# The causal mask in the pass for the row maxima of attention: by matmul, or by VectorE per head

## The chip, the cores and the metric

The kernel runs on one core of a Trainium2 chip. The metric is the device time of one execution in microseconds (us). TensorE multiplies matrices into PSUM (8 banks of 512 float32 columns per partition); VectorE, ScalarE and GpSimd work on tiles of 128 partitions; SyncE issues DMAs. Each engine works through its own list of instructions in order, and semaphores hold one engine until another has come far enough.

## The reference

32 images are cut into 1024 patches and embedded to 64 features; with a class token that is 1025 tokens per image. Three blocks follow, each added to its input: a state-space mixer, causal attention with 4 heads over 2 key and value heads, and a mixture of 8 experts of which 2 are used. Cut to what matters here:

```python
scores = jnp.einsum('bhtd,bhsd->bhts', q, k) / jnp.sqrt(jnp.float32(HD))
causal = jnp.tril(jnp.ones((Tx, Tx), dtype=bool))
scores = jnp.where(causal[None, None], scores, jnp.float32(-1e+30))
att = jax.nn.softmax(scores, axis=-1)
y = jnp.einsum('bhts,bhsd->bhtd', att, v).transpose(0, 2, 1, 3).reshape(Bx, Tx, Cx)
```

The softmax needs, for each query and head, the largest allowed score before it can take exponentials.

## The kernel before

The program has three stages one after the other: `mix`, `attend` (its products for the maxima run from 423.8 to 1878.0 us of the span) and the experts. The change lies in `attend`.

Per image `attend` does this. The normalised input is loaded from another tile (`load_hn`, a_hn<-a_pair_hn, L967), turned into queries and keys by six products (`turn`, L1387) that VectorE multiplies with cosine and sine tables; GpSimd splits the result into three bf16 parts; SyncE writes these to DRAM and reads them back twelve times into a_split (`lay_out`, L987 and L994). Then come two passes over the scores. The first finds each query's largest score, as `score_for_max` (TensorE, L1429) and `take_max` (VectorE, L1295 to L1302). Its 41 items per image (`MAX_ITEMS`) each fill one of two PSUM banks: for query tile t of 128 queries, keys 0 to 128(t + 1), cut at 512 keys. A full item is one head with 512 keys; where only 128 or 256 keys are left, four or two heads share a bank. TensorE may fill a bank when VectorE has taken the item two places back (`max_taken`). The second pass computes the scores again with the maximum subtracted (`score`, L1446), ScalarE takes exponentials (L1150), GpSimd clears what lies above the diagonal (L1053), and TensorE weighs the values (L1467).

The causal mask of the first pass is put on items whose keys end at the diagonal, in two ways. Where the item is one head (384 or 512 columns), VectorE adds the mask `causal` while it takes the maximum, in one instruction (L1295: CUSTOM_DVE_ANT_0 in the profile, with a DVE_READ_ACCUMULATOR2_ANT that writes the result). Where heads share a bank, TensorE adds the mask by a product of the identity and a bf16 mask tile behind each head's scores (L1432, 128 columns), and VectorE takes all the heads' maxima by one reduction (L1298). These shared items are tile 0 and the second part of tile 4 (four heads, 128 columns each), and two items each of tile 1 and of the second part of tile 5 (two heads, 256 columns each): six of the 41, with 16 heads between them.

Every second image its pair is prepared: two loads (`load_pair`, L947 and L948, 513 KB each), an affine step, an add, means and variances on TensorE, logarithms and exponentials, two products on GpSimd (`apply`), and then the two images' `load_hn`.

The order of all this is not written out. `attention_plan` simulates the five engines with a cost and an order number per task (`attention_tasks`) and writes down each engine's list; a cost that changes in one task can move any other task. In that table an item of the first pass costs TensorE 0.06 more for each mask, and costs VectorE 0.08 plus 0.00104 per column.

## Time and profile before

| what | value |
|---|---|
| median of 3 runs | 3423.09 us (3421.29 to 3445.23) |
| the profiled execution | 3399.14 us |
| its span, first to last instruction | 3397.4 us |
| TensorE busy | 3019.4 us, 16831 matmuls |
| VectorE busy | 2361.6 us, 4418 instructions |
| ScalarE, GpSimd busy | 1794.7 us, 1004.7 us |

The profiled execution lies under the fastest of the timed runs, so sums over its trace are set against its own time. The views used are: the page with its shares; stretches of the span with each engine's busy time and the clock granted to TensorE; one line's instructions with what they waited for and who waited for them; waits by who waited for whom; and instructions in order of time. Matmuls are pipelined, so a matmul's duration is longer than what it keeps the engine from the next one.

### The profile page before, as it was taken

The page shows a single profiled execution, that of the slowest core. Times are in us where ns is not written, and L with a number is a line of the kernel's source. Part 1 is how long each engine was busy: PE and PEld are TensorE (multiplying, and loading weights), DVE is VectorE, ACT ScalarE, POOL GpSimd, SP SyncE. Part 2 cuts the span into 40 slices and gives each one's busy share as a digit, 9 for nine tenths or more (in the row PEclk, how much of TensorE's full clock was granted, in tenths as well). Part 3 has the DMA queues.
Part 4 walks back from the last instruction along what each step waited for, and adds up shares of the span by engine and source line. Part 5 has one row for each costly group of instructions (what it writes and reads, how often), then busy time and mean ns, then how long its engine had stood idle before and what let it go on. Part 6 is the DMA issues. An engine that isn't in the chain of part 4 may idle for free. (4 is left out here: it accounts for less than half of the span.)

```text
span 3397.4 us, 48544 instructions
## 1 busy us (share of the span) xinstructions
PE 3019.4 (89%) x16831; PEld 1255.4 (37%) x16831; DVE 2361.6 (70%) x4418; ACT 1794.7 (53%) x2758; POOL 1004.7 (30%) x1115
## 2 busy tenths in 40 slices
PE   6883599999899999999999589999999999999998
PEld 2331234434444344444444233333333333333333
DVE  3897277877787788788877366666666666666665
ACT  4661225555455565556645455555555555555554
POOL 0000244444444454544442112222222222212221
PEclk7996569989899899999998789999999999999999
DMA  3213334323443344444332100000000000000000
GB/s 119 91 61 98 80 74 87 66 67 80 87 88 79 72 81 87 88 87 88 69 60 36 29 19 26 25 25 25 25 25 25 23 24 20 25 26 25 25 25 13
DMA packets 79201, 185.08 MB, mean 54 GB/s; under 512 B 23248, under 2 KB 23248, under 8 KB 78832
## 3 DMA queue, kind: packets, MB, share of 16 engines
q1 hardware_dynamic: 78384, 179.49, 22.9%
q8 instruction: 137, 2.24, 0.3%
q10 hardware_dynamic: 576, 2.49, 0.3%
q14 instruction: 104, 0.85, 0.1%
HBM read 93.40 MB, written 71.21 MB: 48 GB/s over the span
## 5 line engine op out<-in xcount | busy, mean ns | idle before, releaser
L1150 ACT ACTIVATE a_probs<-psum 128x516 f32<-128x516 f32 (+5 forms) x1152 | 658.7, 599 | 523.4 <-PE psum L1446 494.7
L1746 ACT ACTIVATE e_gate<-psum,unscale 128x512 f32<-128x512 f32 (+2 forms) x712 | 486.2, 686 | 606.5 <-PE psum L1988 596.7
L1988 PE MATMUL psum<-e_halves,w 128*128 128x512 f16 (+2 forms) x2846 | 729.7, 382 | 18.8 <-ACT e_gate L1746 18.8
L1881 DVE SCALAR_TENSOR_TENSOR e_hidden<-psum,unscale,e_gate 128x512 f32<-128x512 f32 (+2 forms) x711 | 528.0, 744 | 263.2 <-PE psum L1988 196.3
L1298 DVE TENSOR_REDUCE a_maxima<-psum 128x1 f32<-128x512 f32 (+2 forms) x704 | 463.2, 683 | 138.3 <-PE psum L1429 79.4
L1429 PE MATMUL psum<-a_split 96*128 96x512 bf16 (+3 forms) x1536 | 503.4, 355 | 30.1 <-DVE a_maxima L1298 11.4
L1446 PE MATMUL psum<-a_split 99*128 99x258 bf16 (+5 forms) x2304 | 463.9, 285 | 24.3 <-ACT a_probs L1150 20.2
L1988 PEld LDWEIGHTS psum<-e_halves,w 128*128 128x128 f16 (+2 forms) x2846 | 288.2, 107 | 502.2 <-issue 217.7
L1998 PE MATMUL psum<-e_hidden,late 128*64 128x512 f32 (+1 forms) x1048 | 346.3, 632 | 63.3 <-DVE e_hidden L1881 62.8
L1053 POOL TENSOR_SCALAR_AFFINE_SELECT a_probs<-a_probs 128x256 f32<-128x256 f32 x512 | 204.2, 407 | 601.4 <-ACT a_probs L1150 597.0
L1295 DVE CUSTOM_DVE_ANT_0 a_allowed<-psum,a_causal 128x384 f32<-128x384 f32 (+1 forms) x512 | 303.8, 616 | 96.1 <-PE psum L1429 94.4
L1467 PE MATMUL psum<-a_probs,a_values 128*32 128x258 f32 (+4 forms) x4608 | 338.1, 407 | 0.0
L1709 POOL TENSOR_TENSOR e_added<-e_added,e_weighed 128x512 f32<-128x512 f32 x128 | 177.0, 1383 | 481.5 <-DVE e_weighed L1891 481.5
L1891 DVE TENSOR_TENSOR e_weighed<-psum,e_spread 128x512 f32<-128x512 f32 x258 | 177.9, 690 | 144.8 <-PE psum L2006 74.8
L1446 PEld LDWEIGHTS psum<-a_split 99*128 99x128 bf16 (+1 forms) x2304 | 194.3, 100 | 225.7 <-ACT a_probs L1150 101.4
L1709 POOL TENSOR_TENSOR e_added<-e_weighed 128x512 f32<-128x512 f32 x64 | 81.2, 1269 | 662.5 <-DVE e_weighed L1891 662.5
L1429 PEld LDWEIGHTS psum<-a_split 96*128 96x128 bf16 x1536 | 153.2, 101 | 319.5 <-DVE a_maxima L1298 132.6
L1387 PE MATMUL psum<-a_hn,late 64*96 64x342 f32 x384 | 178.3, 548 | 56.0 <-DMA a_hn<-a_pair_hn 48.2
L2002 PE MATMUL psum<-e_hidden,late 126*128 126x512 f32 (+1 forms) x392 | 207.6, 611 | 2.5 <-DVE e_hidden L1881 2.5
L1467 PEld LDWEIGHTS psum<-a_probs,a_values 128*32 128x32 f32 x4608 | 122.0, 112 | 157.5 <-issue 115.4
L1752 ACT ACTIVATE e_spread<-psum 128x512 f32<-128x512 f32 x258 | 153.9, 597 | 1.0
L1998 PEld LDWEIGHTS psum<-e_hidden,late 128*64 128x64 f32 x1048 | 70.9, 139 | 186.3 <-DVE e_hidden L1881 139.1
(236 smaller groups left out, 3652.5 us busy)
## 6 DMA issues: line engine op xcount, KB each, us to landing
a_split<-scratch_parts SPq DMA_DIRECT2D x192, 128.2 KB, 4.6
scratch_parts<-a_parts SPq DMA_DIRECT2D x32, 577.1 KB, 3.7
a_split<-scratch_parts SPq DMA_DIRECT2D x192, 64.1 KB, 4.9
e_x<-scratch_x SPq DMA_DIRECT2D x17, 513.0 KB, 4.5
e_h<-scratch_h SPq DMA_DIRECT2D x17, 513.0 KB, 5.3
scratch_h<-h SPq DMA_DIRECT2D x16, 513.0 KB, 4.4
scratch_mixed<-o SPq DMA_DIRECT2D x16, 513.0 KB, 4.4
a_pair_h<-scratch_h SPq DMA_DIRECT2D x16, 513.0 KB, 5.1
```

The lines of the kernel that those rows point to most:

```text
L1150: act.activation(pr[(2 * at + half) % RING][0:keys, :, 0:n], psum[0:keys, b:b + 2, 0:n], ACT.Exp, scale=HD ** -0.5).then_inc(exps, 1)
L1295: dve.tensor_tensor_reduce(allowed[at % 2][:, 0:n], got[:, 0:n], causal[:, 512 - n:512], 1.0, -3e38, ALU.add, ALU.max, mx[:, part, col:col ...
L1298: dve.tensor_reduce(mx[:, part, col:col + (heads - 1) * TILES + 1:TILES], got[:, 0:heads * n].rearrange("p (h n) -> p h n", h=heads), AX_X ...
L1429: ins = pe.matmul(to[:, a * n:(a + 1) * n], x[0:SPLIT, h + a, P * tile:P * (tile + 1)], x[0:SPLIT, NH + (h + a) // 2, first:first + n], st ...
L1446: ins = pe.matmul(bank[b][0:keys, 0:n], x[0:BIASED, NH + half, P * j:P * j + keys], x[0:BIASED, 2 * half + a, first:first + n], start=True ...
L1467: ins = pe.matmul(summed[32 * h:32 * (h + 1), first - lo:hi - lo], v[m % 2][:, j, h // 2, :], pr[(at + h // 2) % RING][:, h % 2, 0:n], sta ...
L1709: pool.tensor_tensor(added[f][:, :], (weighed[0] if p == 1 else added[f])[:, :], weighed[p][:, :], ALU.add).then_inc(adds, 1)
L1746: act.activation(gate[y % GATE_RING][0:held, :], bank[A_BANKS[y % 2]][0:held, :], ACT.Silu, scale=chip.unscale[0:held, 0:1]).then_inc(gate ...
L1881: dve.scalar_tensor_tensor(hidden[i][0:held, :], bank[B_BANKS[y % 2]][0:held, :], chip.unscale[0:held, 1:2], gate[y % GATE_RING][0:held, : ...
L1988: ins = pe.matmul(to[0:held, :], weights[:, at:at + held], cut(halves[slot][b], c), start=part == 0, stop=part == 1)
L1998: return pe.matmul(to[D * half:D * (half + 1)], w2(e // 2, FULL, half), h[e], start=start, stop=stop)
L2002: return pe.matmul(to, w2(PAIRS + q, held), h[NE + j][0:held], start=start, stop=stop)
```

## The change

Every item whose keys end at the diagonal now gets its mask from VectorE, whether heads share the bank or not: one masked reduction per head, each into its own column of the maxima, and the semaphore is raised by the last. TensorE's identity products are gone. The planner's costs follow: no mask on TensorE, and 0.08 per head on VectorE.

```diff
-def diagonal_alone(q):
+def on_diagonal(q):
-    tile, _, heads, first, n, _ = MAX_ITEMS[q]
-    return tile < TILES and heads == 1 and first + n == P * (tile + 1)
+    tile, _, _, first, n, _ = MAX_ITEMS[q]
+    return tile < TILES and first + n == P * (tile + 1)
...
-            masks = 0 if diagonal_alone(q) or q >= N_MAX - 3 else heads
-            task("pe", ("max", m, q), 0.03 + cols * 0.00042 + 0.06 * masks, order, ("layout", m, 0),
+            task("pe", ("max", m, q), 0.03 + cols * 0.00042, order, ("layout", m, 0),
-            task("dve", ("take", m, q), 0.08 + cols * 0.00104, order, ("max", m, q), back("take", m, q, N_MAX, 1))
+            task("dve", ("take", m, q), 0.08 * (heads if on_diagonal(q) else 1) + cols * 0.00104, order, ("max", m, q), back("take", m, q, N_MAX, 1))
...
-                if diagonal_alone(q):
-                    dve.tensor_tensor_reduce(allowed[at % 2][:, 0:n], got[:, 0:n], causal[:, 512 - n:512], 1.0, -3e38,
-                                             ALU.add, ALU.max, mx[:, part, col:col + 1]).then_inc(max_taken, 1)
+                if on_diagonal(q):
+                    for a in range(heads):
+                        cols, to = slice(a * n, (a + 1) * n), col + a * TILES
+                        ins = dve.tensor_tensor_reduce(allowed[at % 2][:, cols], got[:, cols], causal[:, 512 - n:512],
+                                                       1.0, -3e38, ALU.add, ALU.max, mx[:, part, to:to + 1])
+                    ins.then_inc(max_taken, 1)
...
-                    masked = first + n == P * (tile + 1) and not diagonal_alone(q)
                     for a in range(heads):
                         ins = pe.matmul(to[:, a * n:(a + 1) * n], x[0:SPLIT, h + a, P * tile:P * (tile + 1)],
-                                        x[0:SPLIT, NH + (h + a) // 2, first:first + n], start=True, stop=not masked)
-                        if masked:
-                            ins = pe.matmul(to[:, (a + 1) * n - P:(a + 1) * n], chip.ident16[:, :],
-                                            chip.mask_q16[:, :], start=False, stop=True)
+                                        x[0:SPLIT, NH + (h + a) // 2, first:first + n], start=True, stop=True)
```

How it moves instructions is seen at three places. The first is TensorE's list at the first item of an image in the middle of the stage (image 10): products for the maxima (L1429), masks (L1432), scores (L1446), and the output product of another image (L1409). Before:

```order
L1429 MATMUL psum<-a_split 128x128
L1432 MATMUL psum<-mask_q,ident 128x128
L1429 MATMUL psum<-a_split 128x128
L1432 MATMUL psum<-mask_q,ident 128x128
L1429 MATMUL psum<-a_split 128x128
L1432 MATMUL psum<-mask_q,ident 128x128
L1429 MATMUL psum<-a_split 128x128
L1432 MATMUL psum<-mask_q,ident 128x128
L1409 MATMUL psum<-a_y,late 64x384
L1446 MATMUL psum<-a_split 128x258 x2
L1429 MATMUL psum<-a_split 128x256
L1432 MATMUL psum<-mask_q,ident 128x128
```

The same place of the changed kernel (the same calls, under other line numbers: L1430 for L1429, L1444 for L1446, L1411 for L1409, L1465 for L1467):

```order
L1430 MATMUL psum<-a_split 128x128 x4
L1444 MATMUL psum<-a_split 128x258 x2
L1411 MATMUL psum<-a_y,late 64x384
L1430 MATMUL psum<-a_split 128x256 x2
L1444 MATMUL psum<-a_split 128x258 x2
L1465 MATMUL psum<-a_probs,a_values 32x258 x8
L1430 MATMUL psum<-a_split 128x256 x2
```

The masks are gone, and the output product and a pair of scores have changed places. The second place is VectorE's list there; before, it reads the shift's reduction, one reduction of four heads, the residual of an earlier image, and two reductions of two heads:

```order
L1309 TENSOR_REDUCE a_shift<-a_maxima 128x33
L1298 TENSOR_REDUCE a_maxima<-psum 128x4
L1334 TENSOR_TENSOR a_x<-a_z,psum 64x384
L1298 TENSOR_REDUCE a_maxima<-psum 128x2 x2
L1295 ISA a_allowed,a_maxima<-psum,a_causal 128x384
```

In the changed kernel (ISA is the masked reduction, and the row behind it the read of its accumulator):

```order
L1311 TENSOR_REDUCE a_shift<-a_maxima 128x33
L1296 ISA a_allowed,a_maxima<-psum,a_causal 128x128
L1296 ISA a_maxima 128x1
L1296 ISA a_allowed,a_maxima<-psum,a_causal 128x128
L1296 ISA a_maxima 128x1
L1296 ISA a_allowed,a_maxima<-psum,a_causal 128x128
L1296 ISA a_maxima 128x1
L1296 ISA a_allowed,a_maxima<-psum,a_causal 128x128
L1296 ISA a_maxima 128x1
L1336 TENSOR_TENSOR a_x<-a_z,psum 64x384
L1296 ISA a_allowed,a_maxima<-psum,a_causal 128x256
L1296 ISA a_maxima 128x1
```

One instruction for four heads has become four with four reads. The third place is SyncE's list around the load of the normalised input of image 14, the first of pair 7. Before, the loads of the next pair's h and mixed input stand ahead of the write of the parts and their twelve reads (L994, of which ten are left out here between the two pieces), and a_hn2 comes after the stores and a_z1:

```order
L960 DMA scratch_z<-a_pair_z 128x1026
L947 DMA a_pair_h<-scratch_h 128x1026
L948 DMA a_pair_xc<-scratch_mixed 128x1026
L987 DMA scratch_parts<-a_parts 96x3078
L994 DMA a_split0<-scratch_parts 16x4x1026
```

```order
L994 DMA a_split0<-scratch_parts 16x2x1026
L1012 DMA scratch_x2<-a_x2 64x1026
L1014 DMA scratch_x2<-a_x2 64x1
L974 DMA a_z1<-scratch_z 64x1026
L967 DMA a_hn2<-a_pair_hn 64x1026
```

In the changed kernel (the same calls, each one line number lower):

```order
L993 DMA a_split0<-scratch_parts 16x2x1026
L1011 DMA scratch_x2<-a_x2 64x1026
L1013 DMA scratch_x2<-a_x2 64x1
L973 DMA a_z1<-scratch_z 64x1026
L946 DMA a_pair_h<-scratch_h 128x1026
L947 DMA a_pair_xc<-scratch_mixed 128x1026
L966 DMA a_hn2<-a_pair_hn 64x1026
```

The pair's two loads now stand directly ahead of a_hn2. In the whole list a load of a_hn stands directly behind such a pair of loads 7 times before and 15 times in the changed kernel.

## Rows read from the trace of the kernel before

**Rows 1.** The page, busy us, share of the span and instructions of each engine.

```profile
PE 3019.4 (89%) x16831; PEld 1255.4 (37%) x16831; DVE 2361.6 (70%) x4418; ACT 1794.7 (53%) x2758; POOL 1004.7 (30%) x1115
```

**Rows 2.** Stretches: length, busy PE, PEld, DVE, ACT, POOL, PEclk, DMA share, GB/s.

```profile
560.00:920.00 360.00, 333.65 (x2514) 150.39 (x2511) 274.52 (x615) 198.23 (x346) 165.19 (x209) 0.91 0.39 80
920.00:1650.00 730.00, 692.36 (x5400) 315.87 (x5399) 584.11 (x1321) 426.73 (x741) 355.02 (x442) 0.95 0.41 83
```

**Rows 3.** Line L1309: durations ns min/median/max, first and last start.

```profile
L1309 DVE TENSOR_REDUCE a_shift<-a_maxima x32: 266/269/273, 462.2 to 1880.4; 128x33 f32<-128x99 f32 x32
```

**Rows 4.** Line L1429: TensorE idle before it, us and times, by releaser.

```profile
  DVE a_maxima L1298: 144.1, 322
  DVE a_maxima L1295: 105.8, 240
```

**Rows 5.** Waits of TensorE (total us, times, longest): 560 to 920, then 920 to 1650.

```profile
PE psum L1387 <- DMA a_hn<-a_pair_hn: 14.1, 4, 6.3
PE psum L1387 <- DMA a_hn<-a_pair_hn: 10.9, 9, 3.9
```

**Rows 6.** Line L1432, the masks: its products, and who waited for them.

```profile
L1432 PE MATMUL psum<-mask_q,ident x512: 219/219/314, 423.9 to 1863.7; 128*128 128x128 bf16 x171
...
  DVE a_maxima L1298: 52.5, 60
```

**Rows 7.** Timeline of TensorE (start, us): masks at full, then at half clock.

```profile
1007.62 0.22 PE L1432 MATMUL psum<-mask_q,ident 128*128 128x128 bf16 x1
1007.68 0.27 PE L1429 MATMUL psum<-a_split 96*128 96x256 bf16 x1
...
1001.54 0.31 PE L1432 MATMUL psum<-mask_q,ident 128*128 128x128 bf16 x1
1001.65 0.31 PE L1429 MATMUL psum<-a_split 96*128 96x128 bf16 x1
```

**Rows 8.** Timeline of VectorE: reductions and masked reductions one behind the other.

```profile
457.39 0.68 DVE L1298 TENSOR_REDUCE a_maxima<-psum 128x1 f32<-128x512 f32 x1
457.99 0.68 DVE L1295 CUSTOM_DVE_ANT_0 a_allowed<-psum,a_causal 128x512 f32<-128x512 f32 x1
...
458.60 0.69 DVE L1295 CUSTOM_DVE_ANT_0 a_allowed<-psum,a_causal 128x512 f32<-128x512 f32 x1
...
1015.76 0.54 DVE L1295 CUSTOM_DVE_ANT_0 a_allowed<-psum,a_causal 128x384 f32<-128x384 f32 x1
...
1016.24 0.55 DVE L1295 CUSTOM_DVE_ANT_0 a_allowed<-psum,a_causal 128x384 f32<-128x384 f32 x1
```

**Rows 9.** Groups by line and form on VectorE: count, busy us, mean ns, idle before.

```profile
L1295 DVE CUSTOM_DVE_ANT_0 a_allowed<-psum,a_causal 128x512 f32<-128x512 f32 x256 | 169.1, 682 | 39.7 <-PE psum L1429 38.9
L1295 DVE CUSTOM_DVE_ANT_0 a_allowed<-psum,a_causal 128x384 f32<-128x384 f32 x256 | 135.4, 551 | 56.4 <-PE psum L1429 55.5
L1298 DVE TENSOR_REDUCE a_maxima<-psum 128x4 f32<-128x512 f32 x64 | 44.3, 692 | 35.5 <-PE psum L1432 33.0
L1295 DVE DVE_READ_ACCUMULATOR2_ANT a_maxima<- 128x1 f32 x512 | 41.6, 81 | 0.0
```

**Rows 10.** Timeline of SyncE, then TensorE: a_hn for pair 6.

```profile
866.31 0.53 SPq L947 DMA_DIRECT2D a_pair_h<-scratch_h  x1
...
867.41 0.48 SPq L967 DMA_DIRECT2D a_hn<-a_pair_hn  x1
...
876.18 1.42 PE L1387 MATMUL psum<-a_hn,late 64*96 64x342 f32 x2 [6.30 <-DMA a_hn<-a_pair_hn]
```

**Rows 11.** The same for pair 7, with the next pair's loads sent earlier.

```profile
947.82 0.91 SPq L947 DMA_DIRECT2D a_pair_h<-scratch_h  x1
...
963.48 1.74 SPq L967 DMA_DIRECT2D a_hn<-a_pair_hn  x1
...
971.07 0.78 PE L1387 MATMUL psum<-a_hn,late 64*96 64x342 f32 x2 [0.17 <-DMA a_hn<-a_pair_hn]
```

**Rows 12.** Stretch of 10 us behind the wait of 6.3 us; columns as in rows 2.

```profile
876.20:886.20 10.00, 9.86 (x36) 3.04 (x37) 4.75 (x11) 2.82 (x5) 3.72 (x5) 0.54 0.01 2
```

## The prediction

> **What bounds the kernel now.** I read the page first: TensorE is busy 89% of the span, VectorE 70% [rows 1]. A busy share is a mean over stages, and the change lies in attention alone, so next comes the view of stretches: in both stretches of attention TensorE is busy 93 to 95% and VectorE 76 to 80%, at a granted clock of 0.91 and 0.95 [rows 2]. The work repeats per image. The reduction that closes an image's maxima (L1309) starts 32 times from 462.2 to 1880.4 us [rows 3], so an image takes 1418.2 / 31 = 45.7 us and a pair 91.5. TensorE is the bound there, but not freely: before its products for the maxima (L1429) it sat idle 322 and 240 times until VectorE had taken an earlier item [rows 4], 562 waits among 41 x 32 = 1312 items, 43%. The two engines hand two PSUM banks to and fro, and either can hold up the other. TensorE has a third kind of stop: the load of a new image's normalised input (a_hn), on which its turned products (L1387) wait [rows 5].
>
> **TensorE: removed products.** 512 identity products go, 16 per image [rows 6]. Their row says 219 ns each, but that is latency of a pipelined product; what it occupies is the distance to the next start. At full clock a mask starts at 1007.62 and its successor at 1007.68, 0.06 us; at half clock the distance is 0.11 us [rows 7]. At a clock of 0.93, between the two of [rows 2], some 14% of the time is at half clock, so one costs 0.86 x 0.06 + 0.14 x 0.11 = 0.067 us, and 512 of them 34 us. Bounds: nothing, if each saved piece only brings the next wait closer; 34 us, if all reaches the end. I take 33, near the whole, because TensorE is busy 93 to 95% there.
>
> **VectorE: four or two instructions for one.** The six affected items of an image are two of four heads with 128 columns and four of two heads with 256. One reduction over 512 columns goes from each; a masked reduction per head comes, with a read of its accumulator. Durations mislead here too: the next instruction starts before the last has ended. From start to start a reduction takes 0.60 us (457.39 to 457.99), a masked one over 512 columns 0.61 (457.99 to 458.60), one over 384 columns 0.48 (1015.76 to 1016.24), the accumulator's read included [rows 8]. That is 0.13 us per 128 columns, so I estimate 0.22 us for 128 and 0.35 for 256. An item of four heads grows from 0.60 to 0.88, one of two heads from 0.60 to 0.70: 2 x 0.28 + 4 x 0.10 = 0.96 us per image, 31 us in all. The far bound is that nothing overlaps: 682 and 551 ns for 512 and 384 columns give 289 and 420 for 128 and 256, with 81 for the read; against 692 ns (I use it for both forms) that is 2 x (4 x 370 - 692) + 4 x (2 x 501 - 692) = 2.8 us per image, 90 us [rows 9]. I take 31, since the pairs of [rows 8] are the same instruction back to back.
>
> The Trainium skill speaks against the change here: its page "VectorE: DVE Perf Modes", section "The TRN2 errata — SBUF-src ops pay a fixed extra latency per instruction", gives every VectorE instruction that reads PSUM a fixed 120 cycles at 0.96 GHz beside one per element, and asks for few, long ones. By it 128 columns would be an estimated 258 ns, 256 would be 392 and the reduction over 512 658; the trace has 0.60 for that last one, so it disagrees and the trace decides. By the page VectorE would gain 40 us instead of 31, and the part passed on below would be 12 instead of 9.
>
> How much of the 31 us reaches TensorE? Where VectorE waits for the masks now, 60 of the 192 affected items [rows 6], the items come earlier by four or two masks (0.24 or 0.12 us), which pays for the 0.28 or 0.10. Of the other 69%, 43% meet a TensorE that waits for the item: 31 x 0.69 x 0.43 = 9 us. Nothing and 31 are the bounds; the count of waits is the row nearest to it. What covers the rest is VectorE's 20 to 24% of idle time; without this cover all 31 would count.
>
> **Moved instructions.** The planner's numbers move most of attention's order. Most of it is a matter of one place, and I cost it at nothing: the maxima stay interleaved with the scores, one item to a score. The preparation of a pair comes later with its loads, some passes on GpSimd and ScalarE; these are busy 49 and 58% in the second stretch [rows 2] and have room, so I cost that at nothing too, and if it had none, it would show in the same wait for a_hn. One move I can price. On SyncE's queue the loads of a pair's h and mixed input (513 KB each, L947 and L948) stand directly ahead of a load of a_hn 7 times before and 15 times now; the eight new places are the first images of pairs 7 to 14. The trace shows both arrangements. At 866.31 the pair's loads are issued and a_hn at 867.41; TensorE starts on it at 876.18, after 8.8 us [rows 10]. At 963.48, with the pair's loads sent before the layout, it is issued and TensorE starts at 971.07, after 7.6 us [rows 11]. The two issues cost another 1.1 us, so a_hn comes some 2.3 us later. The waits agree: in 560 to 920 us, which holds pairs 3 to 6, the four waits for a_hn sum to 14.1 us, 3.5 each; in 920 to 1650, which holds pairs 7 to 14, all such waits sum to 10.9, 1.4 per pair [rows 5]. Eight pairs at 2.1 to 2.4 us more: +17 to 19 us; I take 18. Bounds: 0, if the new order also lets TensorE come later to these products; and 8 x (6.3 - 1.4) = 39, if all wait as long as the longest.
>
> The clock follows these stops: in the 10 us behind the longest it reads 0.54 [rows 12]. Over the two stretches it is 0.91 and 0.95, so pairs 7 to 14 at the lower one would lose 0.04 x 91.5 = 3.7 us each, 29 in all; the other bound is 0, as not every dip is made by such a stop. I take 10: the extra wait is about a third of the longest, and a third of the 4.6 us lost behind that, 1.5, comes to 12 in eight pairs, less a little where TensorE would have waited anyway.
>
> **Sum.** -33 + 9 + 18 + 10 = +4 us. The profiled execution took 3399.14 us, 1.7 more than its span, and would become 3403. The median of the runs shown, 3423.09, lies 24 us above it (they reach from 3421 to 3445), so I predict 3427. A change of less than 1%, 34 us, is about what a measurement of this kernel cannot tell from none.
>
> **Rivals.** (A) The forecast: the saving is real, and the order hands it back. Chance 0.38; by itself 3410 to 3445.
> (B) The saving comes through. The eight loads come later, but TensorE comes to them later as well, so no new stops: -33 + 9 = -24, 3399. For it: only the queue's order is known, not when it will be issued. Against it: in pairs 7 to 14 there are nine waits for a_hn already, so a later landing finds little slack [rows 5]. Chance 0.25.
> (C) Slower: the stops get long enough to leave the clock at half for the whole stretch behind them. Place: a_hn for the first images of pairs 7 to 14. Price: if they wait 4.9 us, halfway from the mean of pairs 3 to 6 to their longest, the wait adds 8 x (4.9 - 1.4) = 28 and the clock, 0.54 for 10 us, 8 x 4.6 = 37: -33 + 9 + 28 + 37 = +41, 3464. It decides from about +7 us per pair, where the 24 us of saving are spent and another 34 are lost. For it: the masks gone, TensorE arrives at the wait sooner while the load does not come sooner. Against it: the mean of pairs 3 to 6 is 3.5, not 4.9. Chance 0.22.
> (D) The new order suits the chip better than the old one: the waits of [rows 5], 25 us, vanish with the saving intact: -24 - 25 = -49, 3374. Against it: the pair's loads are ahead of a_hn more often. Chance 0.15.
> That the masks stay or that VectorE's work is not done is excluded by the order of the built program, where both are seen.
>
> **The numbers.** The likeliest case gives 3427. The range 3390 to 3470 takes in A, B, most of C with its 3464 and leaves out D and the far end of C, about 2 in 10. The bounds of full overlap on VectorE, 90 instead of 31, would add at most 0.69 x 0.43 x 59 = 18 us and stay inside it. Faster by over 1% (under 3389) is D and a little of B: 0.17. Slower by over 1% (over 3457) is C and the end of A: 0.23. Within 1%: 0.60.
>
> **What would show it.** In the changed kernel's profile: no products of the mask's line; masked reductions over 128 and 256 columns, 256 of each, about 0.22 and 0.35 us from start to start; TensorE's waits for VectorE before L1429's products a few us longer in total; waits for a_hn of 3 us or so at nearly every pair, 25 us more or less becoming 43, with the clock of 920 to 1650 us nearer 0.91 than 0.95. The prediction is wrong in its main step if these waits stay at 25 us or fewer, and wrong in its first if the time per image, in pairs whose waits are alike, does not fall by about 0.7 us.

## Result and profile after

The changed kernel takes 3493.65 us (median of 4 runs, 3486.68 to 3495.07) beside 3431.76 us of the kernel before on the same chip: a ratio of 1.0195, interval 1.0154 to 1.0235. It is slower by 1.95%, outside the range of 3390 to 3470 us. The profiled executions stand 94 us apart (3493.07 and 3399.14). The medians of the kernel before differ between sessions (3409 to 3432), so below every kernel is given as a ratio to its own session's runs of the kernel before; one per cent is 34 us. The changed kernel ran only on that chip, four times beside four runs of the kernel before, so what another kernel gives back of its 1.95% is known to some 0.5%, 17 us, by the two intervals.

The page's busy line of the changed kernel answers to [rows 1]:

```profile
PE 3071.5 (88%) x16319; PEld 1238.5 (35%) x16319; DVE 2406.9 (69%) x5250; ACT 1797.6 (51%) x2758; POOL 1005.6 (29%) x1115
```

512 matmuls are gone and 832 VectorE instructions have come, but TensorE is busy 52 us longer. Stretches of the changed kernel (length, busy time and count of PE, PEld, DVE, ACT, POOL, then PEclk, DMA share, GB/s): the two of [rows 2], and the whole stage from the first to the last reduction of L1311 (L1309 before):

```profile
560.00:920.00 360.00, 331.09 (x2303) 140.86 (x2302) 273.50 (x781) 191.91 (x334) 160.03 (x200) 0.88 0.37 77
920.00:1650.00 730.00, 671.00 (x4600) 284.35 (x4602) 549.48 (x1559) 385.59 (x665) 318.60 (x398) 0.87 0.36 74
461.00:1976.30 1515.30, 1397.40 (x9767) 590.56 (x9767) 1158.68 (x3321) 806.06 (x1401) 652.34 (x836) 0.88 0.35 71
```

The same whole stage of the kernel before:

```profile
462.20:1880.40 1418.20, 1339.83 (x10271) 603.39 (x10275) 1114.40 (x2513) 803.89 (x1404) 651.42 (x836) 0.93 0.38 76
```

The granted clock was 0.91 and 0.95 in the two stretches and is 0.88 and 0.87. The whole stage is 97 us longer; what lies ahead of it and behind it differs by 3 us. The line of the shift's reduction answers to [rows 3], 48.9 us per image where it was 45.7:

```profile
L1311 DVE TENSOR_REDUCE a_shift<-a_maxima x32: 246/270/271, 461.0 to 1976.3; 128x33 f32<-128x99 f32 x32
```

Waits of TensorE in the changed kernel (total us, times, longest), which answer to [rows 5]: for a_hn in 560 to 920 us, then the larger ones of 920 to 1650 us.

```profile
PE psum L1389 <- DMA a_hn<-a_pair_hn: 10.7, 5, 5.3
```

```profile
PE psum L1389 <- DMA a_hn<-a_pair_hn: 21.0, 9, 4.8
PE psum L1444 <- ACT a_probs L1149: 9.2, 26, 0.6
PE psum L1430 <- DVE a_maxima L1296: 8.5, 27, 0.5
PE psum L1430 <- DVE a_maxima L1300: 8.2, 14, 1.4
PE psum L1430 <- DVE a_maxima L1304: 5.9, 4, 1.8
```

The waits for a_hn sum to 31.7 us; they were 25.0, and 43 were forecast. Three rows of the kernel before in 920 to 1650 us show that the waits of the maxima's products for VectorE grew more, from 10.0 to 22.6 us:

```profile
PE psum L1429 <- DVE a_maxima L1298: 5.1, 8, 1.2
PE psum L1429 <- DVE a_maxima L1295: 4.3, 15, 0.6
...
PE psum L1429 <- DVE a_maxima L1302: 0.6, 2, 0.4
```

**Where the time went.** TensorE's granted clock has two levels, full and half. A microsecond at half clock does the work of half a microsecond at full clock, so a stage splits into what half clock loses (half of the time there, summed over the clock records) and the rest. TensorE also idles in that time, so this is the most that the lower clock can have cost. The kernel before was 198 us at half clock: 99 lost, and 1418 - 99 = 1319 us are left, which is also 1418.2 x (1 - 0.93) = 99 from the row above. The changed kernel was 375 us there: 187 lost, 1328 left. By this split 88 of the 97 us go with the clock and 9 with the rest. Those 9 are a saving and stops: 512 products at 0.06 us are 31 us less, and TensorE's idle time between the two reductions grew from 78 to 118 us (length less busy time in the two rows above), of which 28 us are waits for VectorE's maxima and 8 us waits for a_hn. The profile does not yet say why the clock fell.

VectorE's new instructions cost what was forecast. Its timeline at the head of an image, and its groups by form (count, busy us, mean ns, idle before):

```profile
1006.27 0.29 DVE L1296 CUSTOM_DVE_ANT_0 a_allowed<-psum,a_causal 128x128 f32<-128x128 f32 x1
1006.49 0.08 DVE L1296 DVE_READ_ACCUMULATOR2_ANT a_maxima<- 128x1 f32 x1
1006.49 0.29 DVE L1296 CUSTOM_DVE_ANT_0 a_allowed<-psum,a_causal 128x128 f32<-128x128 f32 x1
...
1007.85 0.42 DVE L1296 CUSTOM_DVE_ANT_0 a_allowed<-psum,a_causal 128x256 f32<-128x256 f32 x1
1008.20 0.08 DVE L1296 DVE_READ_ACCUMULATOR2_ANT a_maxima<- 128x1 f32 x1
1008.20 0.42 DVE L1296 CUSTOM_DVE_ANT_0 a_allowed<-psum,a_causal 128x256 f32<-128x256 f32 x1
```

```profile
L1296 DVE CUSTOM_DVE_ANT_0 a_allowed<-psum,a_causal 128x256 f32<-128x256 f32 x256 | 96.2, 419 | 35.0 <-PE psum L1430 34.6
L1296 DVE CUSTOM_DVE_ANT_0 a_allowed<-psum,a_causal 128x128 f32<-128x128 f32 x256 | 59.1, 286 | 25.8 <-PE psum L1430 24.4
```

From start to start 128 columns take 0.22 us and 256 take 0.35; the durations, 286 and 419 ns, would have overstated them as those of [rows 9] did.

### The profile page after: what moved, and what is told of

Read it like the earlier page. It is cut to its first block and busy times, and to the rows that moved or that the text cites. A ratio compares the mean times of both kernels' runs of the same rounds, so it can differ in the third digit from the quotient of the medians.

```text
span 3491.3 us, 48352 instructions
## 1 busy us (share of the span) xinstructions
PE 3071.5 (88%) x16319; PEld 1238.5 (35%) x16319; DVE 2406.9 (69%) x5250; ACT 1797.6 (51%) x2758; POOL 1005.6 (29%) x1115
## 5 line engine op out<-in xcount | busy, mean ns | idle before, releaser
L1296 DVE CUSTOM_DVE_ANT_0 a_allowed<-psum,a_causal 128x128 f32<-128x128 f32 (+3 forms) x1024 | 456.8, 485 | 179.7 <-PE psum L1430 176.4
L1430 PE MATMUL psum<-a_split 96*128 96x512 bf16 (+3 forms) x1536 | 505.7, 371 | 53.8 <-DVE a_maxima L1296 19.9
L1444 PE MATMUL psum<-a_split 99*128 99x258 bf16 (+5 forms) x2304 | 474.9, 294 | 31.7 <-ACT a_probs L1149 23.9
L1300 DVE TENSOR_REDUCE a_maxima<-psum 128x1 f32<-128x512 f32 x512 | 338.1, 682 | 83.0 <-PE psum L1430 76.6
L1465 PE MATMUL psum<-a_probs,a_values 128*32 128x258 f32 (+4 forms) x4608 | 355.6, 425 | 0.0
L1444 PEld LDWEIGHTS psum<-a_split 99*128 99x128 bf16 (+1 forms) x2304 | 198.6, 103 | 254.2 <-ACT a_probs L1149 122.9
L1430 PEld LDWEIGHTS psum<-a_split 96*128 96x128 bf16 x1536 | 145.0, 104 | 375.4 <-DVE a_maxima L1296 147.3
L1389 PE MATMUL psum<-a_hn,late 64*96 64x342 f32 x384 | 191.4, 585 | 64.7 <-DMA a_hn<-a_pair_hn 57.8
L1465 PEld LDWEIGHTS psum<-a_probs,a_values 128*32 128x32 f32 x4608 | 125.7, 116 | 166.8 <-issue 121.1
```

Source lines behind the costliest of these rows:

```text
L1296: ins = dve.tensor_tensor_reduce(allowed[at % 2][:, cols], got[:, cols], causal[:, 512 - n:512], 1.0, -3e38, ALU.add, ALU.max, mx[:, part, ...
L1300: dve.tensor_reduce(mx[:, part, col:col + (heads - 1) * TILES + 1:TILES], got[:, 0:heads * n].rearrange("p (h n) -> p h n", h=heads), AX_X ...
L1430: ins = pe.matmul(to[:, a * n:(a + 1) * n], x[0:SPLIT, h + a, P * tile:P * (tile + 1)], x[0:SPLIT, NH + (h + a) // 2, first:first + n], st ...
L1444: ins = pe.matmul(bank[b][0:keys, 0:n], x[0:BIASED, NH + half, P * j:P * j + keys], x[0:BIASED, 2 * half + a, first:first + n], start=True ...
L1465: ins = pe.matmul(summed[32 * h:32 * (h + 1), first - lo:hi - lo], v[m % 2][:, j, h // 2, :], pr[(at + h // 2) % RING][:, h % 2, 0:n], sta ...
```

## Experiments

The order of all engines comes from the planner's costs, so the edit and the order can be parted. All eighteen kernels, with the stage from the first to the last shift reduction in the profiled run (us), its time at half clock, and what is left without half of that:

| kernel | ratio to before (interval) | stage | half clock | rest |
|---|---|---|---|---|
| before | 1 | 1418 | 198 | 1319 |
| changed | 1.0195 (1.0154 to 1.0235) | 1515 | 375 | 1328 |
| e1 edit, old order | 0.9989 (0.9969 to 1.0010) | 1443 | 279 | 1304 |
| e2 new order, no edit | 1.0224 (1.0200 to 1.0248) | 1505 | 342 | 1335 |
| e3 change, pairs at -5.3 | 1.0078 (1.0040 to 1.0116) | 1453 | 313 | 1296 |
| e4 change, a_hn first | 1.0136 (1.0108 to 1.0163) | 1477 | 330 | 1312 |
| e5 old order, both masks | 1.0011 (0.9999 to 1.0023) | 1437 | 238 | 1318 |
| e6 old order, no masks | 0.9969 (0.9948 to 0.9991) | 1419 | 239 | 1300 |
| e7 change, no multiply | 1.0167 (1.0141 to 1.0193) | 1495 | 368 | 1311 |
| e8 before, no multiply | 0.9951 (0.9932 to 0.9971) | 1413 | 218 | 1304 |
| e9 change, waits filled | 1.0189 (1.0143 to 1.0236) | 1493 | 241 | 1372 |
| e10 e1, pairs at -4.5 | 0.9985 (0.9957 to 1.0013) | 1422 | 236 | 1304 |
| e11 e1, a_hn first | 0.9946 (0.9920 to 0.9972) | 1432 | 264 | 1301 |
| e12 change, pairs at -4.5 | 0.9959 (0.9933 to 0.9985) | 1412 | 213 | 1305 |
| e13 change, no wait for a_hn | 1.0084 (1.0054 to 1.0114) | 1482 | 341 | 1311 |
| e14 before, no wait for a_hn | 0.9945 (0.9926 to 0.9965) | 1410 | 201 | 1310 |
| e15 e3, no wait for a_hn | 1.0023 (1.0003 to 1.0043) | 1433 | 270 | 1298 |
| e16 e12, a_hn first | 0.9966 (0.9948 to 0.9984) | 1429 | 247 | 1305 |

Apart from e9, the last column spans 39 us and the stage 105 us; half of the half-clock time spans 88. A profile is one execution and the ratio comes from others, so single rows can differ by some 20 us. The profile of the kernel before is a quick one: its granted clock is 0.923 over the span, where its runs of the four later sessions have 0.917 to 0.919 in the mean.

The same split can be made over all runs, as each has its span and its mean granted clock: span times (1 - clock) is lost, the remainder is the rest. In the mean of its session e2 loses 53 us more to the clock than the kernel before and has 22 us more of the rest; e13 beside e14 has 42 and 7. The changed kernel loses 348 us, the kernel before 277 to 282 in the later sessions. Where an order is slow here, most of the difference, not all of it, goes with the clock.

**The edit and the order.** e1 has the changed instructions with the old costs, so that every list keeps its old order (the diff is against the changed kernel); e2 has the old instructions with the new costs, by the same lines the other way round in the kernel before.

```diff
...
+            masks = 0 if diagonal_alone(q) or q >= N_MAX - 3 else heads
...
-            task("pe", ("max", m, q), 0.03 + cols * 0.00042, order, ("layout", m, 0),
+            task("pe", ("max", m, q), 0.03 + cols * 0.00042 + 0.06 * masks, order, ("layout", m, 0),
...
-            task("dve", ("take", m, q), 0.08 * (heads if on_diagonal(q) else 1) + cols * 0.00104, order, ("max", m, q), back("take", m, q, N_MAX, 1))
+            task("dve", ("take", m, q), 0.08 + cols * 0.00104, order, ("max", m, q), back("take", m, q, N_MAX, 1))
```

> The changed kernel's instructions, with the planner's costs of the kernel before, so that all five engines' lists stand in the old order. Theory O (the order costs the time, the edit itself saves some): about 24 us under the kernel before, near 3405, the clock of the attention stage at 0.93 or more. Rival V (VectorE's additional instructions cost the time): as slow as the changed kernel, near 3490.

> The kernel before, its identity products and all, with the planner's costs of the changed kernel, so that all lists stand in the new order. Theory O: slower than the changed kernel by the masks it still has, some 24 us: near 3515, with image times that alternate between 45 and 55 us. Rival V: about the kernel before, 3430.

The stage of e2:

```profile
463.40:1968.70 1505.30, 1409.07 (x10263) 621.89 (x10263) 1134.84 (x2513) 807.90 (x1401) 651.99 (x836) 0.89 0.35 71
```

All 512 masks are there (10263 matmuls), the old reductions too, and the clock reads 0.89 where the same instructions in the old order had 0.93. The order alone costs 2.24%, 76 us; the edit alone -0.1%, nothing that can be told from none. The whole loss is the order's. Theory O had the place right and its sizes wrong: e1 was to lie 24 us under the kernel before, at a clock of 0.93, and came out even with it at 0.90; e2 was to lie 24 us over the changed kernel and stands level with it (1.0224 and 1.0195).

The new order does not need longer waits for a_hn to be slow. From 480 to 1750 us TensorE waits for it, in e2 and then in the kernel before:

```profile
PE psum L1392 <- DMA a_hn<-a_pair_hn: 24.2, 12, 3.3
```

```profile
PE psum L1387 <- DMA a_hn<-a_pair_hn: 28.1, 15, 6.3
```

**The edit in its two halves.** e5 is e1 with the identity products kept, so VectorE's new work comes and TensorE's saving does not. e6 is the kernel before without the identity products and with its reductions as they were. The diff is that of e5 against e1; e6 takes the same lines out of the kernel before.

```diff
+                    masked = first + n == P * (tile + 1) and not diagonal_alone(q)
...
-                                        x[0:SPLIT, NH + (h + a) // 2, first:first + n], start=True, stop=True)
+                                        x[0:SPLIT, NH + (h + a) // 2, first:first + n], start=True, stop=not masked)
+                        if masked:
+                            ins = pe.matmul(to[:, (a + 1) * n - P:(a + 1) * n], chip.ident16[:, :],
+                                            chip.mask_q16[:, :], start=False, stop=True)
```

> Old order, VectorE's masked reductions, and the 512 identity products kept on TensorE as well, which change nothing in the maxima. The edit in the old order came out even with the kernel before. Theory B (a balance: TensorE saves some 30 us and VectorE's work gives as much back): this kernel has the cost without the saving and lies 25 to 35 us over the kernel before. Theory K (the saving on TensorE is given back by the clock, and VectorE's work is covered): within 10 us of the kernel before, with a clock in the attention stage above that of the edit in the old order (0.90).

> The kernel before without the identity products and without any other mask in those six items (the maxima then also cover keys above the diagonal), VectorE's six reductions as before, old order. Theory B: the whole saving shows, 25 to 34 us under the kernel before. Theory K: less than 12 us under it, with a lower clock in the attention stage than before (0.94).

VectorE's work costs 0.11% on top of the kernel before (4 us, interval 0 to 8) and, in e1, 0.20% on top of e6 (7 us); 9 were forecast. The saving is worth 0.31% (11 us; by the interval 3 to 18) and 0.22% beside e5 (7 us), not 33. That is what theory K expected of e5 (within 10 us) and, just, of e6 (less than 12), and not theory B. The stage of e6:

```profile
460.20:1879.50 1419.30, 1334.88 (x9775) 572.03 (x9779) 1112.84 (x2514) 802.55 (x1404) 651.67 (x836) 0.92 0.37 76
```

About 500 products fewer, and 1419 us as in the profile of the kernel before: without the clock's loss it would be 19 us shorter (1300 beside 1319), and 41 us more at half clock take 20 back. But that profile of the kernel before is the quick one. Over all runs of the session e6 has 18 us less of the rest and loses 5 us more to the clock (standard error 4); e1 beside e5 has 17 us less and loses 12 more (standard error 5, from two sessions). So some 18 of the 31 us of products came off the work, and the clock gave back a part of that, which these runs do not fix.

**Stops for a_hn: earlier pairs, or a_hn first.** e3 lets the planner prepare each pair an image earlier. e4 changes SyncE's list in 15 places (its expectation says 14): the load of a_hn ahead of the next pair's two loads.

```diff
-        at = 2 * q - 4.3
+        at = 2 * q - 5.3
```

```diff
+    sp = plan["sp"]
+    for i in range(len(sp) - 1):
+        if sp[i][0] == "load_pair" and sp[i + 1][0] == "load_hn" and sp[i + 1][1] == 2 * sp[i][1] - 2:
+            sp[i], sp[i + 1] = sp[i + 1], sp[i]
```

> The changed kernel with the order number of a pair's preparation one image earlier (5.3 for 4.3). The logarithms of a pair then stand 1.06 images ahead of the first turned product at every pair, where the changed kernel has 0.56 to 0.61. Theory O, in the form that the late preparation costs the time: waits for a_hn near 0, time per pair near 90 us, about 3400. Rival (the time is lost in VectorE's work or in collisions that have nothing to do with the pair's preparation): within 20 us of the changed kernel, 3475 to 3495.

> The changed kernel with each load of a_hn for a pair's first image put ahead of the next pair's two loads on SyncE's queue, 14 places. By the term of the prediction (a_hn lands 2.3 us later behind them): waits for a_hn fall by 14 x 2 = 28 us to below 10, and the clock dips behind them go; 40 us faster than the changed kernel or more, near 3450. Rival (the place in the queue is not what makes the long images long): less than 15 us.

Waits of TensorE for a_hn from 480 to 1750 us: the changed kernel, then e3, then e4.

```profile
PE psum L1389 <- DMA a_hn<-a_pair_hn: 34.4, 16, 5.3
```

```profile
PE psum L1389 <- DMA a_hn<-a_pair_hn: 10.8, 11, 2.3
```

```profile
PE psum L1393 <- DMA a_hn<-a_pair_hn: 11.6, 9, 2.8
```

Both take 23 us of waits away. e4 gives back 0.6% of the 1.95% (20 us) and e3 1.2% (40 us). With the same waits left they still stand 20 us apart, so these stops cannot be the whole price. Neither run met an expectation: e3, at 3439 us, lies between theory O's 3400 and the rival's 3475 to 3495, and e4 between the 40 us or more of the one and the less than 15 of the other.

**A VectorE instruction held up by GpSimd.** In the long images of the changed kernel VectorE was late in a place of its own. GpSimd's row, then VectorE's:

```profile
976.64 2.37 POOL L1088 TENSOR_TENSOR a_parts<-a_by_cos,a_by_sin 96x1026 bf16<-96x1026 f32 x1
```

```profile
976.84 2.58 DVE L1323 TENSOR_TENSOR a_by_query<-a_by_query,a_den_recip 128x384 f32<-128x384 f32 x1
```

and TensorE behind it:

```profile
980.67 0.39 PE L1430 MATMUL psum<-a_split 96*128 96x512 bf16 x1 [1.35 <-DVE a_maxima L1300]
```

The multiply takes 0.56 us at its median, 2.58 here. e7 and e8 leave this multiplication (by the softmax's reciprocal sums) out of the changed kernel and of the kernel before:

```diff
-                dve.tensor_tensor(cells, cells, ratio.unsqueeze(2).to_broadcast([P, w // 32, 32]), ALU.mult)\
-                   .then_inc(scaled, 1)
-                dve.wait_ge(scaled, START + n + 1)
```

> The changed kernel without VectorE's multiplication by the reciprocal of the softmax's sums (its output is left unnormalised). In the changed kernel that instruction took up to 2.6 us where GpSimd was at work on SBUF, against 0.56 alone, 38 us in all beyond its own time, 15 more than in the kernel before. Theory S (these collisions are a large part of the new order's price): against the next run, which does the same to the kernel before, the difference shrinks from 77 us to 40 or less. Rival (they are not): it stays at 65 or more.

> The kernel before without the same multiplication. It loses 51 us of VectorE's work and 24 us of collisions. If VectorE held nothing up it stays within 10 us of the kernel before; if its late turns hold TensorE up, 20 to 50 us faster.

Between the two lie 2.16% (74 us), as much as between e2 and the kernel before: the rival's 65 or more, and not theory S's 40 or less. The hold-ups are real and are not the price. (e8 by itself is 17 us faster than the kernel before, between its two expectations.)

e7 shows one thing more. TensorE's waits in it from 480 to 1750 us:

```profile
PE psum L1386 <- DMA a_hn<-a_pair_hn: 54.9, 16, 7.0
...
PE psum L1427 <- DVE a_maxima L1296: 12.0, 38, 0.5
PE psum L1427 <- DVE a_maxima L1300: 2.3, 8, 0.4
```

The waits for the maxima, 43 us in the changed kernel and 20 in the kernel before, are down to 14, those for a_hn are up from 34 to 55, and the price of the order is the same. With one kind of stop shortened, another grew.

**Stops filled with work.** e9 puts eight products of constants ahead of the wait for a_hn at the first image of 13 pairs.

```diff
+                if c == 0 and m % 2 == 0 and m >= 6:
+                    for _ in range(8):
+                        pe.matmul(shared[:, 0:THIRD], chip.const(C_MEAN), chip.const(C_COS, THIRD), start=True, stop=True)
```

> The changed kernel with eight products of constants on TensorE (their result is overwritten) ahead of the wait for a_hn of each first image from pair 3 on, 13 places: an estimated 8 x 0.29 = 2.3 us each, from the distance of the same kind of product of 128 rows and 342 columns, where the waits are 2.4 us in the mean. Theory K (the price of a stop is mostly the lower clock behind it): the clock of the attention stage rises from 0.88 and the kernel is 20 us or more faster than the changed one, below 3475. Rival (the stop itself is the price, the low clock only goes with it): the products take up time where a wait is short, and the kernel is the same or 5 to 15 us slower.

One filled place (the eight products are sixteen records), and the stage:

```profile
973.64 4.76 PE L1389 MATMUL psum<-consts 128*128 128x342 f32 x16
978.33 0.81 PE L1392 MATMUL psum<-a_hn,late 64*96 64x342 f32 x2
```

```profile
456.10:1948.90 1492.80, 1402.84 (x9975) 614.35 (x9975) 1156.57 (x3320) 805.67 (x1401) 653.54 (x836) 0.92 0.35 72
```

The waits for a_hn fall to under 1 us and the clock rises to 0.92. But each of the 13 fills takes 4.8 to 4.9 us, 62 in all and twice what was estimated, where 35 us of waits had stood, and the rest column grew by 44 us. The expected gain of 20 us or more did not come: what was given to the clock was paid in fill. The fill was too long to part stop from clock.

**Other leads of the pairs.** e10 and e12 set the pair's plan time to -4.5, with the old costs and with the change's own; e11 is e1 with e4's swap, which acts in 7 places.

```diff
-        at = 2 * q - 4.3
+        at = 2 * q - 4.5
```

> The changed kernel's instructions in an order made with the old costs and a pair's order number of 4.5 for 4.3: the logarithms then stand 0.75 to 0.94 images ahead of the first turned product at every pair, and a pair's loads stand ahead of a_hn in 2 places. Theory O (late preparation of the pair costs the time): at or under the edit in the old order, 3385 to 3410. Rival (the old order was good by chance in other ways): 3425 or more.

> The changed kernel's instructions in the old order, with a_hn put ahead of the next pair's loads in the 7 places where it stands directly behind them. In the changed kernel that was worth 30 us in 14 places. Theory O: 10 to 15 us faster than the edit in the old order, near 3395, which would beat both kernels. Rival: no difference over 5 us.

> The changed kernel with its own costs and a pair's order number of 4.5 for 4.3: the preparation 0.97 to 1.06 images ahead at pairs 4 to 15 (0.72 at pair 3), two places with a pair's loads ahead of a_hn. Against the run with 5.3 (1.06 at every pair, three places) it differs by little in that respect and by much in the rest of the order. Theory O: near that run, 3415 to 3440. Rival (the rest of the order decides): anything from 3400 to 3480, with the waits for a_hn below 15 us all the same.

The stage of e12:

```profile
463.10:1875.20 1412.10, 1332.30 (x9761) 570.17 (x9761) 1130.60 (x3316) 797.45 (x1395) 651.04 (x836) 0.92 0.38 76
```

One digit in one line of the table turns the change's order from 2% slower into 0.4% faster than the kernel before, with the clock back at 0.92. In the plan, the distance from a pair's logarithms on ScalarE to its first turned product is 0.56 to 0.61 images at pairs 3 to 15 of the changed kernel, 0.53 to 1.08 before, and 0.97 to 1.06 in e12 from pair 4 on (0.72 at pair 3). e3 has about the same lead as e12 and is 40 us slower, so the lead is not the whole of it. e12, at 3401 us, lies under theory O's 3415 to 3440, as the rival allowed; e10 and e11 fell where theory O had them. From 480 to 1750 us TensorE waits longer for ScalarE's exponentials in e12 than in the changed kernel (26.2 us beside 15.8) and much less for VectorE's maxima (12 beside 43). e11 and e12 are faster than the kernel before by 0.5% and 0.4%, and so faster than both.

**The wait taken away by other data.** In e13, e14 and e15 the turned products read a constant table instead of a_hn. All transfers stay. e16 joins e12 and e4.

```diff
-                if c == 0:
-                    pe.wait_ge(hn_loaded[m % HN_RING], START + (m // HN_RING + 1) * 16)
-                          hn[m % HN_RING][0:D, third * THIRD:(third + 1) * THIRD], start=True, stop=True)\
+                          chip.const(C_COS + third * THIRD, THIRD)[0:D, :], start=True, stop=True)\
```

> The changed kernel whose turned products read a constant table of the same shape instead of a_hn, so they never wait for its load; all transfers and all other work stay (queries and keys are then not those of the input). It is read against the kernel before with the same edit. Theory W, the price of the new order is the stops for a_hn and the clock that dips behind them: the stage's time at half clock falls from 375 to under 250 us, and the gap to the other kernel is under 20 us (0.6%). Rival S, the stops cost only their own length (36 us here against 28): both kernels lose about that, and the gap stays near 60 us (1.8%). Rival R, the rest of the order (what is interleaved with what) carries the price: this kernel loses under 36 us and the gap stays at 45 us or more.

> The kernel before with the same edit (turned products read a constant table, no wait for a_hn). Theory W: it loses its 28 us of waits and part of its 198 us at half clock, 0.985 to 0.992 of the kernel before. Rival S: 28 us, 0.992. Rival R: at most 28 us, as TensorE only meets the next wait sooner, 0.992 to 1.0.

> The changed kernel with pairs planned at -5.3 and, as in the two others, no wait for a_hn. With the waits it came to 1.0078 of the kernel before at 12.9 us of such waits. Theory W: no waits are left to tell the orders apart, so it comes within 10 us of the changed kernel without waits. Rival R: it stays 20 us or more apart from that.

> The changed kernel with pairs planned at -4.5 (0.9959 of the kernel before by itself) and a_hn's load put ahead of the pair's loads on SyncE. Theory W: where stops for a_hn are left they shorten, as they did with the change's instructions in the old order (0.9989 to 0.9946); 0.991 to 0.995. Rival R: nothing left to gain, 0.995 to 0.998.

The stages of e13 and of e14:

```profile
452.50:1934.10 1481.60, 1384.30 (x9767) 584.40 (x9767) 1157.97 (x3320) 805.02 (x1401) 653.34 (x836) 0.88 0.36 73
```

```profile
449.50:1859.90 1410.40, 1345.33 (x10271) 603.18 (x10275) 1115.67 (x2513) 803.53 (x1404) 652.25 (x836) 0.93 0.38 76
```

Without the stop the new order still runs at 0.88, the old at 0.93. The change gives back 1.1% (38 us), the kernel before 0.55% (19 us); 1.39%, 47 us, stay between them. That is what theory R expected (45 or more) and neither W (under 20) nor S (near 60); W's half-clock time of under 250 us came out at 341. The change's loss of 38 us is a little over R's bound of 36, by less than the intervals can tell. e14 fell in R's range, e15 stays 21 us from e13 (19 by the medians, where R asked for 20) and e16 finds nothing left, as R had it.

What holds TensorE up once a_hn does not, from 480 to 1750 us, in e13:

```profile
PE psum L1442 <- ACT a_probs L1149: 31.9, 56, 2.8
PE psum L1428 <- DVE a_maxima L1296: 16.7, 53, 0.5
PE psum L1428 <- DVE a_maxima L1300: 14.3, 25, 1.4
```

and in e14:

```profile
PE psum L1444 <- ACT a_probs L1150: 18.7, 41, 2.1
PE psum L1427 <- DVE a_maxima L1298: 9.8, 18, 1.4
...
PE psum L1427 <- DVE a_maxima L1295: 6.0, 23, 0.6
```

Without the wait for a_hn, TensorE stops more often in the new order for ScalarE's exponentials and for VectorE's maxima, many short waits in place of one. With it, the waits for the exponentials hardly differ (15.8 us in the changed kernel, 14.1 before). Both kernels without a_hn's waits have the same rest (1311 and 1310 us) and differ by 140 us at half clock.

## Why the prediction was wrong

**What bounds the kernel.** TensorE is the bound, as was read. But the stage's length followed its clock more than its count of products, and the sum treated the clock as a consequence of one stop.

**TensorE's removed products, -33.** This term was mis-sized: 11 and 7 us in the two pairs of kernels that part it. The price per product stood (0.06 us at full clock); the step that failed was to pass 33 of 34 us to the end. In e6 some 18 us of work did go, about 6 of the 31 in full-clock products turned into idle time (78.4 to 84.4 us in the profiles), and the clock took a part back. The lower bound, nothing, was the nearer one. By the prediction's own sign this step was wrong: 11 us are 0.3 us per image, where 0.7 were asked for.

**VectorE's new work, +31, of which 9 reach TensorE.** The pitches came out as estimated, 0.22 and 0.35 us. The part passed on was 4 and 7 us. That 9 came near it is luck, as the 43% were misread: [rows 4] counts weight loads and products together. Its two lines sum to 250 us, where TensorE's idle time in the whole stage is 78. For the products alone the same two lines are

```profile
  DVE a_maxima L1298: 11.4, 27
  DVE a_maxima L1295: 9.1, 29
```

These are 56 waits among 1312 items, 4%, and by them the sum would have been 31 x 0.69 x 0.04, 1 us. The Trainium skill, "VectorE: DVE Perf Modes", section "The TRN2 errata — SBUF-src ops pay a fixed extra latency per instruction", would by an estimate from its figures have had 258 and 392 ns. The rows have 0.22 and 0.35 us from start to start (286 and 419 ns is how long each lasts), so they differ from it, and the measurement decides.

**a_hn behind the pair's loads, +18.** The waits grew by 6.7 us in the two stretches, not by 18: at 14 waits they are 2.3 us each, less than the 3 us at nearly every pair that were to be seen. As a price it was near: what the stop costs is 38 us in the new order and 19 in the old, so 19 more, clock included, where 18 + 10 were forecast; but the 19 is known to some 18 us, and the waits grew by only 8 in the whole stage, so the nearness is in part luck. The mechanism is there: loading a_hn first was worth 20 us.

**The clock, +10, and the moved instructions at nothing.** Here the prediction failed. "Most of it is a matter of one place, and I cost it at nothing" was the wrong step: the order alone costs 76 us, and 47 us of it remain when the one move that was priced is made free. The two kernels' lists speak against it as well: of TensorE's 3234 tasks in the stage 2719 stand at another place, 653 of them by one place and the others by up to 86, and 926 of the 1152 scores have another number of products for the maxima ahead of them. The maxima did not stay one to a score. Its sentence that work of GpSimd and ScalarE, if it had no room, "would show in the same wait for a_hn" held in small part: in the stage the waits for a_hn grew by 8 us, those for ScalarE's exponentials by 3 and those for VectorE's maxima by 28. And the bound on the clock, 29 us, came from the two stretches of the kernel before, as if no order could make it worse than the worse of them; it fell to 0.87 and went with 88 us in the profiled pair, and with some 70 by all runs (348 us lost beside 277 to 282).

**The rivals.** C had the sign and named the clock, with a chance of 0.22, but put its place at a_hn, with waits of 4.9 us per pair and 3464 us. The waits were shorter, and removing them leaves the clock at 0.88. The stop it meant can be seen, with the stretch of 10 us behind it at half clock:

```profile
986.18 1.42 PE L1389 MATMUL psum<-a_hn,late 64*96 64x342 f32 x2 [3.24 <-DMA a_hn<-a_pair_hn]
```

```profile
986.00:996.00 10.00, 9.68 (x33) 2.87 (x34) 4.59 (x10) 2.94 (x5) 3.73 (x5) 0.50 0.01 2
```

It is one kind of fall among others. Twenty microseconds later TensorE stops for VectorE, and the clock falls behind that too:

```profile
1005.60 0.38 PE L1430 MATMUL psum<-a_split 96*128 96x128 bf16 x4 [1.80 <-DVE a_maxima L1304]
```

```profile
1006.60:1010.00 3.40, 3.40 (x22) 1.03 (x20) 1.92 (x11) 0.90 (x2) 0.88 (x4) 0.50 0.03 5
```

The longest stretch at half clock, 27 us, has no wait for a_hn in the 10 us ahead of it; from 1552.9 to 1564 us TensorE's listed waits are four short ones for the maxima:

```profile
1562.90:1590.20 27.30, 27.12 (x129) 11.96 (x129) 14.34 (x41) 10.10 (x20) 8.72 (x13) 0.50 0.48 89
```

```profile
PE psum L1430 <- DVE a_maxima L1296: 1.4, 4, 0.4
```

Sorted by what TensorE waited for in the 10 us ahead of each fall (10 us is a choice of this text), 99 us at half clock begin behind a wait for a_hn in the changed kernel (65 before), 208 behind one for the maxima without one for a_hn (20 before), and 34 behind no listed wait (68 before). So the growth stands where the scores and maxima meet, which the prediction costed at nothing. This sorts one profile of each kernel, and a wait ahead of a fall need not be its cause.

The Trainium skill, "TensorE: Matmul & The Clock Gate", section "A second HAM failure mode: psum-queue depth-cycling", tells of a kernel that cycles its products through PSUM banks, idles for short moments between groups of them, and whose clock goes to and fro between its two levels. The traces here agree in part: two banks are handed to and fro, the waits for them grew from 22 to 50 us between the first and the last shift reduction, and the half-clock time from 198 to 375 us. But e7 has 19 us of such waits there and 368 us at half clock, so these waits alone do not make it.

**What is shown and what stays open.** Shown: the order costs the time, with or without the edit; the collisions of VectorE with GpSimd do not account for it. The stops for a_hn account for about 19 us of the difference by e13 and e14, known to some 18, and e2 pays the whole price without longer waits for a_hn. By all runs most of what is left goes with the clock: 53 of 75 us between e2 and the kernel before, 42 of 49 between e13 and e14. That the lower clock is the cause, and not only a companion of TensorE's stops, is not shown, as e9 paid for its higher clock in fill. Open is which of the moved instructions draws the clock down: the sorting above points to the scores and maxima, but the planner's costs change thousands of places at once, no run moved the scores and maxima alone, and none gave the planner one of its two new costs without the other.

## What to carry to other kernels

Where a planner's costs set the order, time the edit in the old order and the new order without the edit before reading anything into the sum: here the edit was worth nothing and the order 76 us, and 0.2 in one plan time brought them back. Split a TensorE-bound stage into the loss at half clock and the rest, over all runs and not over one profile of each; a part of a saving in the rest may be given back by the clock. Read TensorE's idle time for products alone, as weight loads wait too. And count in the built lists how far instructions moved before calling a move small; price a move of hundreds of instructions with a bound on both sides, never at nothing because each moves by one place.

## What the runs showed of the hardware

VectorE's multiply of two SBUF operands takes 0.56 us, and 2.58 us when it starts 0.20 us behind a GpSimd TENSOR_TENSOR of 2.37 us; it ends 0.41 us after that one. The Trainium skill, "SBUF — State Buffer", section "SBUF: two separate sides", has a VectorE operation with two SBUF inputs and a GpSimd operation that reads SBUF exclude each other for a whole instruction; this row agrees. It lengthened single images and left the gap between the two orders as it was (2.16% without the multiply).

With 512 small products fewer (e6, about 31 us of them at full clock) the work and stops of the kernel fell by 18 us over all runs of a session, and the loss to the clock rose by 5.
